# The project stage streamed from block to block, with the gate table and the last tile block kept on chip for the delta stage

## What was changed

The gate table lives in a tile that outlasts the project stage, so its store, its loads and the small copies of it in the delta stage go. The last block's token store is issued on ScalarE's queue, out of a tile (`carried`) that outlasts the stage too and later holds the delta stage's values and output gates; it is awaited only ahead of these loads. Keys are loaded ahead of the tables, and the table loads of two batches go through ScalarE's queue. In the project stage the last three column tiles of a block are turned, and the last four taken, among the first ones of the next block, and the norm's small steps move into the next block's loop. In the delta stage the first chunk's empty image, its memsets and its next loads move behind the diagonal blocks, and the second chunk's key products come earlier.

```diff
-        tok = [sb(f"tok{b}", [P, BLK, QKV]) for b in range(2)]
+        tok = [sb("tok0", [P, BLK, QKV])[:], s["carried"][:].rearrange("p (t n) -> p t n", t=BLK)]
...
-        gb = sb("gb1", [P, TILES, GATES])
+        gb = s["gates"]
...
-            with eng.Fori(0, BLOCKS // 2 - 1) as i:
+            body(0)
+            with eng.Fori(1, BLOCKS // 2 - 1) as i:
...
-                    if not const(n):
-
+                    if not const(n) or n < LAST - 1:
                         sp.wait_ge(xT_done, n + 2)
                         sp.dma_start(xin[1 - b][:], x_v[(i * 2 + 2 + 2 * b) % BLOCKS + 1 - b]).then_inc(x_in[1 - b], 16)
                     if n is LAST:
                         sp.wait_ge(gate_taken, n * BLK + BLK)
                         sp.dma_start(tok_v[n][:, :, QKV:QKV + DV], gate[b][:]).then_inc(tok_out[b], 16)
+                        sp.wait_ge(tok_out[0], 32 * (BLOCKS // 2))
+                        first_keys(sp, s)
                         sp.wait_ge(aT_done, 1)
                         sp.dma_start(s["step"], aT[:]).then_inc(tok_out[0], 16)
                         sp.wait_ge(cT_done, 1)
                         sp.dma_start(s["cum"], cT[:]).then_inc(tok_out[0], 16)
                         sp.wait_ge(gb_done, 1)
-                        sp.dma_start(s["gb"].rearrange("t p c -> p t c"), gb[:]).then_inc(tok_out[0], 16)
-
-                    sp.wait_ge(scaled, n + 1)
-                    sp.wait_ge(tok_taken[0], n * (NCT // 2) + NCT // 2)
-                    sp.wait_ge(tok_taken[1], n * (NCT // 2) + NCT // 2)
-                    sp.dma_start(tok_v[n][:, :, 0:QKV], tok[b][:]).then_inc(tok_out[b], 16)
-                    if n is not LAST:
+                    else:
+                        sp.wait_ge(scaled, n + 1)
+                        sp.wait_ge(tok_taken[0], n * (NCT // 2) + NCT // 2)
+                        sp.wait_ge(tok_taken[1], n * (NCT // 2) + NCT // 2)
+                        sp.dma_start(tok_v[n][:, :, 0:QKV], tok[b]).then_inc(tok_out[b], 16)
                         sp.wait_ge(gate_taken, n * BLK + BLK)
                         sp.dma_start(tok_v[n][:, :, QKV:QKV + DV], gate[b][:]).then_inc(tok_out[b], 16)
 
             pairs(sp, stores)
-            sp.wait_ge(tok_out[0], 32 * (BLOCKS // 2) + 48)
-            first_scores(sp, s)
-            sp.wait_ge(tok_out[1], 32 * (BLOCKS // 2))
+            sp.wait_ge(tok_out[0], 32 * (BLOCKS // 2) + 32)
+            first_gates(sp, s, (0, 1))
+            sp.wait_ge(tok_out[1], 32 * (BLOCKS // 2) - 16)
...
+                    deviations(n + 2)
...
-                    for j in range(NCT + 3):
+                    for j in range(NCT + 3 if n is LAST else NCT):
...
-                            to_tokens(j - 3)
+                            to_tokens(n, j - 3)
+                        elif not const(n) or n:
+                            to_tokens(n - 1, j + NCT - 3)
...
-                    for j in range(NCT + 4):
+                    for j in range(NCT + 4 if n is LAST else NCT):
...
-                            take_tokens(j - 4)
+                            take_tokens(n, j - 4, b)
+                        elif not const(n) or n:
+                            take_tokens(n - 1, j + NCT - 4, 1 - b)
+                        if j == 1 and (not const(n) or n):
+                            normalise(n + 1, 1 - b)
...
+            act.wait_ge(tok_out[0], 32 * (BLOCKS // 2) + 32)
+            first_gates(act, s, (2, 3))
+            act.wait_ge(scaled, BLOCKS)
+            act.wait_ge(tok_taken[0], BLOCKS * (NCT // 2))
+            act.wait_ge(tok_taken[1], BLOCKS * (NCT // 2))
+            act.dma_start(tok_v[LAST][:, :, 0:QKV], tok[LAST % 2]).then_inc(s["carried_out"], 16)
...
+            def sums_of_squares(n):
+                dve.wait_ge(sq_done, n * 2 + 2)
+                dve.wait_ge(scaled, n)
+                nc.vector.tensor_reduce(ss[:], sq[:].rearrange("p t (h d) -> p t h d", d=HK), AX_X, ALU.add
+                                        ).then_inc(ss_done, 1)
...
+                        if m == 0 and (not const(n) or n):
+                            logits_out(n)
+                        if m == 1 and (not const(n) or n):
+                            sums_of_squares(n - 1)
...
+                        if m == 6:
+                            norm_terms(n + 2)
...
-                    norm_terms(n + 2)
-                    dve.wait_ge(sq_done, n * 2 + 2)
-                    dve.wait_ge(scaled, n)
-                    nc.vector.tensor_reduce(ss[:], sq[:].rearrange("p t (h d) -> p t h d", d=HK), AX_X,
-                                            ALU.add).then_inc(ss_done, 1)
-                    logits_out(n + 1)
-
             pairs(dve, blocks)
+            sums_of_squares(LAST)
...
-def first_scores(sp, s):
-
-    tables, rows, steps, keys, landed = s["first"]
+def first_keys(sp, s):
+
+    rows, steps, keys, landed = s["first"]
     for b in range(BATCH):
-        load_scores(sp, s, b * CHUNKS, tables[b], rows[:, b], steps[:, b * H:(b + 1) * H], keys[:, b], landed[b])
-
-
-def load_scores(sp, s, tile, table, rows, step, keys, landed):
-
-    sp.dma_start(table[:], s["gb"][tile]).then_inc(landed, 16)
+        load_keys(sp, s, b * CHUNKS, keys[:, b], landed[b])
+
+
+def first_gates(queue, s, batches):
+
+    rows, steps, keys, landed = s["first"]
+    for b in batches:
+        load_gates(queue, s, b * CHUNKS, rows[:, b], steps[:, b * H:(b + 1) * H], landed[b])
+
+
+def load_keys(sp, s, tile, keys, landed):
+
+    sp.dma_start(keys[:], s["qkvg"][tile, :, 0:2 * DK]).then_inc(landed, 16)
+
+
+def load_gates(queue, s, tile, rows, step, landed):
+
     for k in range(2):
-        sp.dma_start(rows[HP * k:HP * k + HP], s["cum"].rearrange("(n t r) j -> n r t j", t=2, r=2)[tile, k].unsqueeze(0)
+        queue.dma_start(rows[HP * k:HP * k + HP], s["cum"].rearrange("(n t r) j -> n r t j", t=2, r=2)[tile, k].unsqueeze(0)
                      .broadcast_to([HP, 2, P])).then_inc(landed, 16)
-    sp.dma_start(step[:], s["step"].rearrange("(n k) j -> n k j", k=H)[tile].unsqueeze(0).broadcast_to([P, H, P])
+    queue.dma_start(step[:], s["step"].rearrange("(n k) j -> n k j", k=H)[tile].unsqueeze(0).broadcast_to([P, H, P])
                  ).then_inc(landed, 16)
-    sp.dma_start(keys[:], s["qkvg"][tile, :, 0:2 * DK]).then_inc(landed, 16)
...
+        gates = lambda c, b: s["gates"][:, c + b * CHUNKS]
...
-        vb = per("vb", [P, DV])
-        gt = per("gt", [P, DV])
+        vb = [s["carried"][:, b * DV:(b + 1) * DV] for b in G]
+        gt = [s["carried"][:, (BATCH + b) * DV:(BATCH + b + 1) * DV] for b in G]
...
-            sp.wait_ge(set_up, 3 + 3 * BATCH)
-            for k, t in enumerate((U_all, T_all)):
-                sp.dma_start(image[k], t[:]).then_inc(img_set, 16)
+            def empty_image():
+                sp.wait_ge(zero_set, 2)
+                for k, t in enumerate((U_all, T_all)):
+                    sp.dma_start(image[k], t[:]).then_inc(img_set, 16)
...
-                sp.wait_ge(late_done, at(c, b))
                 sp.wait_ge(E_done, at(c, b))
-                load_scores(sp, s, c + 1 + b * CHUNKS, gbt[b], grow[b], step[b], qk[b], qk_in[b])
+                load_gates(sp, s, c + 1 + b * CHUNKS, grow[b], step[b], qk_in[b])
+                load_keys(sp, s, c + 1 + b * CHUNKS, qk[b], qk_in[b])
...
-                if f == 6:
+                if f == (6, 3)[c == 1]:
                     diagonals_out(c, par)
-                if f == 8:
+                if f == (8, 3)[c == 1]:
                     diagonals_in(c)
+                if c == 0 and f == 8:
+                    empty_image()
+                    for b in G:
+                        next_scores(b, c)
                 if f == 13:
                     inverses_out(c, 1)
-                if c + 1 < CHUNKS and f in (4, 8, 12, 13):
+                if 0 < c < CHUNKS - 1 and f in (4, 8, 12, 13):
                     next_scores((4, 8, 12, 13).index(f), c)
...
+                        sp.wait_ge(s["carried_out"], 16)
                         for b in G:
                             load_values(b, 0)
-                            load_gates(b, 0)
+                            load_output_terms(b, 0)
...
-                nc.gpsimd.tensor_copy(late[par][b][:], gbt[b][:, G_ALL:GATES]).then_inc(late_done, 1)
...
-                if f % 4 == 3:
-                    if c:
-                        key_ends(c, f // 4, par)
+                if c == 0 and f == 3:
+                    for b in G:
+                        decayed(0, b, 0)
+                    for b in G:
+                        key_ends(0, b, 0)
+                    nc.gpsimd.memset(eps[:], EPS).then_inc(set_up, 1)
+                    for b in G:
+                        nc.gpsimd.memset(S[b][:], 0.0).then_inc(set_up, 1)
+                        for k in R:
+                            nc.gpsimd.memset(UF[k][b][:], 0.0).then_inc(set_up, 1)
+                if c and f % 4 == 3:
```

(80 more changed lines are left out.)

## The program it belongs to

```python
normed = (x - mu) * jax.lax.rsqrt(var + EPS) * ln_w + ln_b
q = causal_conv_silu(normed @ Wq, conv_q)
k = causal_conv_silu(normed @ Wk, conv_k)
v = causal_conv_silu(normed @ Wv, conv_v)
beta = jax.nn.sigmoid(normed @ Wb)
g = -jnp.exp(A_log) * jax.nn.softplus(normed @ Wa + dt_bias)
q = l2norm(q.reshape(B, T, H, HK)) * HK ** (-0.5)
k = l2norm(k.reshape(B, T, H, HK))
v = v.reshape(B, T, H, HV)
...
def _step(S, inp):
    q_t, k_t, v_t, g_t, b_t = inp
    S = S * jnp.exp(g_t)[..., None, None]
    v_eff = (v_t - jnp.einsum('bhk,bhkv->bhv', k_t, S)) * b_t[..., None]
    S = S + k_t[..., None] * v_eff[..., None, :]
    o_t = jnp.einsum('bhk,bhkv->bhv', q_t, S)
    return (S, o_t)
...
o = o * jax.lax.rsqrt(jnp.mean(o * o, -1, keepdims=True) + EPS) * norm_w
o = o * g_out * jax.nn.sigmoid(g_out)
return x + o.reshape(B, T, DV) @ Wo
```

## Where the time went without the edit

| | us |
|---|---|
| median of 3 runs (lowest, highest) | 1800.53 (1800.23, 1804.51) |
| the profiled execution's own time | 1800.48 |
| its span | 1798.6 |

### Profiler output for the unedited kernel

How to read it: one execution, slowest core, us unless ns; L and a number is a source line. 1 busy time by engine, 2 the same in 40 slices (tenths; PEclk the granted TensorE clock), 3 DMA queues, 4 the chain that set the end, 5 groups by cost and what they waited for, 6 DMA issues and landing times. The chain is left out here.

```text
span 1798.6 us, 30884 instructions
## 1 busy us (share of the span) xinstructions
PE 1530.3 (85%) x10698; PEld 1085.6 (60%) x10698; DVE 1113.7 (62%) x2342; ACT 744.4 (41%) x1630; POOL 660.0 (37%) x571
## 2 busy tenths in 40 slices
PE   6998982389999999985899999997559999999970
PEld 3554542378888888652677777776426666666650
DVE  5898892457777775560557777778525545555545
ACT  5666651024434443462555455452113333333324
POOL 1645435413223330100343565655423333333320
PEclk9998995579999999998999999999669999999995
DMA  3242326655556545143123113103301111111117
GB/s 101 82 163 82 135 110 141 166 120 131 135 144 162 150 121 178 58 154 129 56 82 106 44 60 126 36 25 106 141 21 45 45 48 46 45 48 45 48 36 280
DMA packets 188843, 177.73 MB, mean 99 GB/s; under 512 B 88359, under 2 KB 147419, under 8 KB 188571
## 3 DMA queue, kind: packets, MB, share of 16 engines
q1 hardware_dynamic: 174075, 148.70, 27.9%
q0 software_dynamic: 10400, 22.95, 3.9%
q10 hardware_dynamic: 4224, 4.19, 0.7%
HBM read 115.68 MB, written 60.11 MB: 98 GB/s over the span
## 5 line engine op out<-in xcount | busy, mean ns | idle before, releaser
L599 DVE SCALAR_TENSOR_TENSOR conv_y<-conv_in,taps,conv_y 128x512 f32<-128x512 f32 x192 | 184.2, 977 | 30.0 <-ACT conv_y L464 25.4
L2341 POOL DMA_INDIRECT y<-o,idx x71 | 83.3, 1173 | 242.0 <-DVE o L2484 234.2
L2420 ACT ACTIVATE xsT<-pX 128x256 f32<-128x256 f32 x71 | 27.2, 383 | 304.0 <-PE pX L2365 304.0
L2376 PE MATMUL pG<-w_gu,xsT 128*128 x284 | 135.5, 600 | 1.2 <-ACT xsT L2420 1.1
L2376 PE MATMUL pU<-w_gu,xsT 128*128 x284 | 134.7, 597 | 0.0
L2397 PE MATMUL pD<-late,hT 128*128 x568 | 134.2, 379 | 0.0
L1792 PE MATMUL xQ<-late,last 128*128 128x512 f32 x256 | 124.9, 610 | 8.9 <-ACT late L1948 4.8
L379 PE MATMUL ps_j<-xnT,w_qkv 128*128 128x512 f32 x256 | 128.7, 639 | 0.0
L1747 POOL TENSOR_TENSOR sc<-sc,den 128x1232 f32<-128x1232 f32 x32 | 72.0, 2249 | 109.2 <-DVE den L2168 109.1
L2397 PEld LDWEIGHTS pD<-late,hT 128*128 128x128 f32 x568 | 102.5, 190 | 11.0
L2480 DVE TENSOR_TENSOR o<-pD,late 128x256 f32<-128x256 f32 x71 | 30.2, 425 | 121.5 <-PE pD L2397 121.5
(11 more groups left out here) (338 smaller groups left out, 3640.8 us busy)
## 6 DMA issues: line engine op xcount, KB each, us to landing
qkvg<-tok SPq DMA_DIRECT2D x8, 2048.0 KB, 6.6
qkvg<-gate SPq DMA_DIRECT2D x8, 1024.0 KB, 9.0
steps<-step SPq DMA_DIRECT2D x32, 256.0 KB, 4.3
qks<-qkvg SPq DMA_DIRECT2D x32, 256.0 KB, 4.7
vb<-qkvg SPq DMA_DIRECT2D x32, 256.0 KB, 4.7
gt<-qkvg SPq DMA_DIRECT2D x32, 256.0 KB, 3.3
y<-y SPq DMA_DIRECT2D x16, 512.0 KB, 8.0
vw<-even SPq DMA_DIRECT2D x4, 1232.0 KB
```

The lines of the kernel that those rows point to most:

```text
L599: y = nc.vector.scalar_tensor_tensor(conv_y[m % 4][:], conv_in[b][:, m, k:k + BT], taps[:, m, k:k + 1], conv_y[m % 4][:], ALU.mult, ALU.add)
L2341: nc.gpsimd.indirect_dma_start(out=s["y"].rearrange("t p d -> (t p) d"), out_offset=bass.IndirectOffsetOnAxis(ap=idx[j % 8][:, 0:1], axis= ...
L2376: mm = pe.matmul(to[:], xsT[q][:, c, :], w_gu[:, bass.ds(e, 1), c, k * FF:(k + 1) * FF], start=c == 0, stop=c == KD - 1)
```

## Timing with the edit

The edit saved 2.3% of the run time.

| | us |
|---|---|
| before, median of 4 (lowest, highest) | 1801.99 (1800.23, 1804.51) |
| after, median of 4 (lowest, highest) | 1759.70 (1756.70, 1767.37) |
| ratio after to before, 95% interval | 0.9769 [0.9743, 0.9795] |
| profiled execution of after, its span | 1761.76, 1760.0 |

A forecast was written before the change was run, and what follows sets the result against it. In three stretches ahead of the cross stage the chain through the stage was taken to set the end. Seam 15.5, project blocks 12 and first delta chunk 12 sum to 39.5 us less: 1761 us, between 1746 and 1779.

The forecast's parts named there:

- The project blocks: Project stage: streaming closes VectorE's idle time at block boundaries, but less than half of 30.0 us comes back: 12 us less.
- second bound: Project blocks: TensorE is no less loaded, 31.65 of 34 us at a clock of 0.95, beside VectorE's 30.27.
- The seam between project and delta stage: Without the table's store and loads, and with loads on two queues, TensorE starts the delta stage at 284 to 285 us: 15.5 us less.
- The first chunk's diagonal blocks: Delta stage start: blocks wait on SyncE behind the next chunk's loads; the change lets them go about 8.5 us sooner.
- The second chunk: Delta stage: the second chunk's earlier products should give some 3.5 us more.
- the later chunks: Delta stage after its head: bound by TensorE, so they stay unchanged.
- The strongest way to no gain: Streaming lowers TensorE's clock from 0.95 to 0.87, 2.7 us in each of 8 blocks, and loads land late: about 1800 us.

## Looking back

### Why the prediction of the total was right, and which of its terms were not

The total was forecast at 1761 us and came out at 1759.70, but as a sum of terms that erred both ways: 39.5 us less were forecast and the traces show 38.6, with errors of +3.7, -3.2, +0.3, +6.2 and -7.9 us. That these cancel is luck. The main cause of the outcome is that three waits ahead of the cross stage went or shrank: at the boundaries of the project blocks (15.7 us), between the gate tables and the delta stage's first key products (12.3 us), and of the first diagonal blocks behind SyncE's other issues (8.8 us). They make 36.8 us in the trace; the rest of the delta stage became 9.7 us shorter, and 7.9 us were lost again behind it.

- **The project blocks, 12 us forecast, 15.7 measured.** The forecast took TensorE, busy 31.65 of 34 us at a clock of 0.95, as a second bound that would keep more than half of VectorE's idle time. That step failed. With the blocks' old order alone put back, the gate tables came 15.3 us later and the kernel took 1775.44 us; a block took 31.0 us at a clock of 0.94, against 28.7 us at 1.00 when streamed. So the lower clock belonged to the order, and the same work of TensorE took 27.0 us of a block instead of 28.7. In the old order two short waits of TensorE for VectorE at each block boundary (0.73 and 1.62 us in one) were followed by half-rate products. Streaming leaves one wait of 1.70 us in a block, with the products behind it at full rate; so what at the old boundary lowers the clock is not shown, nor how much of the 2.3 us per block is the clock's. What bounds a block now is VectorE, busy 27.95 of 28.7 us, with TensorE's one wait for it.
- **The seam between project and delta stage, 15.5 us forecast, 12.3 measured** from the gate tables to the first key products. TensorE does begin the delta stage 30.9 us sooner, 15.2 of them beyond the blocks' gain, as forecast. But the forecast ended the seam at this start, and the second batch's load, issued at 264.6 us, landed only at 274.0, with TensorE's work for the last three batches behind it. From 264 to 280 us the DMA engines were at least 83% busy in each 4 us, with the 2 MB token store under way beside the loads; so the first key products gained only 12.3 us. (That the store slowed this load is argued from these numbers; no run leaves the store out.) Two parts of the change carry the gain: with the gate table's store to HBM and its first loads put back the seam was 6.8 us longer, with the last token store ahead of the loads, all on one queue and its landing awaited, 7.5 us. The table's store was expensive for its size: 288 KB in pieces of 72 bytes took 10.2 us, beside 8.9 us for the 2048 KB token store. The Trainium skill ("DMA: Bandwidth & Descriptors", "Specifications") asks for transfers of at least 512 bytes for line rate; this trace agrees, with a seventh of the bytes in a longer time.
- **The first chunk's diagonal blocks, 8.5 us forecast, 8.8 measured.** With that chunk's order alone put back, VectorE had the blocks 15.0 us after the key products instead of 7.2, and the kernel took 1767.65 us. The blocks stood behind other issues in SyncE's program order, as forecast. Of the 8.7 us by which they left late in the kernel before, the next chunk's loads, which the forecast named, took the last 5.9, of which 3.1 were a wait for GpSimd's first decayed product; the first 2.7 went to the end of GpSimd's memsets and to the empty image that waited for them, which the forecast did not name.
- **The second chunk, 3.5 us forecast.** Its key products did come 8.3 us sooner than with its old place, but its diagonal blocks left only 1.8 us sooner, since SyncE had the loads of the first chunk's values to issue before them. With its place alone put back the rest of the delta stage took 3.1 us longer, 477.1 us. In the four traces of kernels that don't differ there it scatters as much, from 470.5 us with the blocks not streamed to 474.0; 477.1 lies above all four. So the size of this term stays unsettled; the limit on it, SyncE's order, is shown.
- **Not forecast: 6.8 us more in the later delta stage.** With both chunks' orders put back the stretch from the first diagonal blocks to the last output was 476.9 us, against 483.7 before. The forecast had the later chunks bound by TensorE and unchanged. What that kernel still lacked were the 28 later loads of the gate table and the small copies of it; that these are the cause is argued, not shown. From the first output to the last, where 3.5 of the 6.8 us lie, the kernel with the first chunk's order alone put back took 395.8 us without these loads, and the kernel before 395.7 with them.
- **Not forecast: 7.9 us lost behind the delta stage.** About 2 us lie in the change of stage, in the trace of the changed kernel and in those of six kernels with a part of the change put back, with no cause found. 5.8 us lie behind it, with TensorE's clock in the cross stage: its first query products ran at half rate for three groups of four products in five of these seven traces and for one in the other two, after the same 17 us without work, and these two lose less than 1 us of the 5.8. In the changed kernel three groups ran so, 3.6 us more than one; the other 2.2 us lie near that stage's end, at a clock of 0.87 against 0.96. The Trainium skill ("TensorE: Matmul & The Clock Gate", "What's actually happening") says that the number of products at the low clock at a kernel's start varies from run to run of one kernel; these traces show the like at the start of a stage that is the same in all of them, with one or three groups of 3.6 to 3.8 us each.

The strongest way to no gain, a clock that falls to 0.87 under the fuller stream, went the other way: the clock rose to 1.00.

### What to carry to other kernels

A busy engine at a lowered clock is not a second bound until it is known where in the block its products run slow: here they did so only behind the block boundary, the streamed order brought the clock from 0.94 to 1.00, and of the 18.3 us by which VectorE's idle time fell 15.7 came back in the stage. At a seam between stages follow the chain to the first product of all operands, not to the first instruction, for a store taken off the chain is still under way beside the loads, here for 14.1 us. On a queue that issues in program order, moving a producer earlier helps only as far as the issues ahead of its transfer let it: 8.3 us earlier became 1.8.

### What the runs showed of the hardware

TensorE's clock went up, from 0.94 to 1.00 in the project blocks, when the last transposes of a block moved among the next block's projections, though one wait of 1.70 us was left in each block. A 2048 KB store took 14.1 us to land when it was issued behind the first loads of the delta stage and 7.2 us when it was issued in front of them. With the store in front, and all loads on one queue, the first key products came 7.5 us later after the tables, though the 256 KB loads of the step table took about as long to land (6.7 us, against 6.6 on ScalarE's queue): they were issued later. The lists of transfers of the changed kernel and of the one with the store first, from 250 to 300 us:

```profile
qkvg<-carried ACTq DMA_DIRECT2D x1, 2048.0 KB, 14.1
...
steps<-step ACTq DMA_DIRECT2D x2, 256.0 KB, 6.6
```

```profile
qkvg<-carried SPq DMA_DIRECT2D x1, 2048.0 KB, 7.2
...
steps<-step SPq DMA_DIRECT2D x5, 256.0 KB, 6.7
```
